# A decoder layer on one core: the causal mask as four whole-array products inside the scores' entry, MLP weights last in the first transfers, and a new order

**Profiler page.** The page is one execution under the profiler, slowest core; times in us unless marked ns, Lnnn a source line. Parts: engine busy times, 40 slices in busy tenths (PEclk is TensorE's granted clock), DMA queues, the critical chain, the costliest instruction groups (busy, mean ns, idle before and its releaser), DMA issues.

```text
span 305.7 us, 9493 instructions
## 1 busy us (share of the span) xinstructions
PE 286.7 (94%) x3813; PEld 230.2 (75%) x3832; DVE 241.6 (79%) x696; ACT 215.3 (70%) x469; POOL 91.5 (30%) x187
## 2 busy tenths in 40 slices
PE   6779999999999999999999999999999999979885
PEld 6657889778787788786878877878877768746664
DVE  2419999864665427969899789998999999999992
ACT  2517689677678787768857868879687687866364
POOL 7302033310201025710561323334454242453100
PEclk9979999999999999999999999999999999999999
DMA  7970010100000000100110000101001010000001
GB/s 231 416 283 2 1 39 10 29 19 6 32 2 2 3 19 18 36 2 19 36 38 19 18 2 19 38 22 32 19 20 36 17 38 3 18 19 19 17 3 51
DMA packets 8683, 12.67 MB, mean 41 GB/s; under 512 B 1088, under 2 KB 7232, under 8 KB 8384
## 3 DMA queue, kind: packets, MB, share of 16 engines
q1 hardware_dynamic: 7488, 10.23, 9.8%
q10 hardware_dynamic: 1152, 1.85, 1.6%
HBM read 9.97 MB, written 2.10 MB: 39 GB/s over the span
## 4 chain that ended last, share of the span: by engine, by line
PE 73%; DVE 8%; ACT 7%; DMA 5%; issue 3%; SPq 2%; POOL 1%; DVEq 0%; ACTq 0%
PE psum L616 22%; PE psum L622 15%; PE psum L628 12%; PE psum L644 6%; PE psum L669 6%; PE psum L653 5%; PE psum L661 5%; DMA xin<-in_xs 5%; ACT hr L534 2%; PE psum L635 2%; ACT hT L539 1%; SPq L198 1%; ACT expB L507 1%; ACT th L524 1%; DVE negmax L1052 1%
## 5 line engine op out<-in xcount | busy, mean ns | idle before, releaser
L1052 DVE TENSOR_REDUCE negmax<-psum 128x16 f32<-128x1024 f32 x16 | 19.5, 1219 | 17.7 <-PE psum L644 17.7
L669 PE MATMUL psum<-wgu_q,xqT 128*128 128x512 bf16 x109 | 28.3, 379 | 3.7 <-ACT xqT L518 1.9
L311 POOL TENSOR_SCALAR probB<-expB,hi_all 128x1024 f32<-128x1024 f32 x16 | 18.0, 1122 | 33.8 <-ACT expB L507 33.8
L669 PEld LDWEIGHTS psum<-wgu_q,xqT 128*128 128x128 bf16 x128 | 11.6, 98 | 12.3 <-ACT xqT L518 1.9
L534 ACT ACTIVATE hr<-hh,codedc,hsc 128x1024 f32<-128x1024 f32 x16 | 19.8, 1235 | 1.5 <-DVE hsc L1247 1.3
L306 POOL TENSOR_TENSOR x1b<-x,vectors_sb 128x256 f32<-128x256 f32 x16 | 11.7, 732 | 28.9 <-DVE x L1139 18.8
L661 PEld LDWEIGHTS psum<-vB,probB 128*64 128x64 f32 x512 | 16.2, 138 | 5.0 <-issue 2.0
L628 PE MATMUL psum<-ident,probA 128*128 128x128 f32 x128 | 19.6, 281 | 0.0
L661 PE MATMUL psum<-vB,probB 128*64 128x34 f32 x512 | 18.0, 225 | 1.5 <-POOL probB L311 1.5
L507 ACT ACTIVATE expB<-psum 128x1024 f32<-128x1024 f32 x16 | 16.4, 1027 | 4.0 <-PE psum L644 3.9
L316 POOL TENSOR_SCALAR vepsD<-mvD 128x1 f32<-128x1 f32 x16 | 5.8, 360 | 43.4 <-DVE mvD L1126 43.4
(11 more groups left out here) (153 smaller groups left out, 826.6 us busy)
## 6 DMA issues: line engine op xcount, KB each, us to landing
xin<-in_xs SPq DMA_DIRECT2D x16, 128.0 KB, 2.1
wgu_f<-in_wgu SPq DMA_DIRECT2D x1, 2048.0 KB, 14.1
out<-fin SPq DMA_DIRECT2D x16, 128.0 KB, 1.7
ctx_sb<-in_ctxT SPq DMA_DIRECT2D x14, 128.0 KB, 2.1
...
```

What stands on the lines that cost most here:

```text
L311: pool.tensor_scalar(probB(n)[:], expB(n)[:], hi_all[:, n:n + 1], E_LO, ALU.min, ALU.max)\
L669: last = pe.matmul(bank(k), x[:, c, :], wgu_q[:, c, f0:f0 + HALF], start=(c == 0), stop=(c == CC - 1))
L1052: dve.tensor_reduce(negmax(n)[:].rearrange("p (r m) -> p r m", r=PC), score_rows(SC_A[n]), AX.X, ALU.max, negate=True)\
```

**Old kernel.**

| what | value |
|---|---|
| median of 3 runs | 309.13 us (307.77 to 309.27) |
| the profiled execution's own time | 307.53 us |
| its span in the profile | 305.7 us |
| TensorE products busy | 286.7 us, 94% |
| TensorE weight loads busy | 230.2 us, 75% |
| VectorE busy | 241.6 us, 79% |
| ScalarE busy | 215.3 us, 70% |
| GpSimd busy | 91.5 us, 30% |
| mean granted TensorE clock | 0.994 |
| moved by DMA | 12.67 MB |

**Computes.**

```python
x = x + self_attention(layernorm(x), Wq, Wk, Wv, Wo)        # 16 heads of 16, causal mask
x = x + cross_attention(layernorm(x), ctx, mask, ...)       # clip, key mask, softmax, layernorm of the delta
x = x + ffn(layernorm(x), w_gate_up, w_down)                # BitLinear: weights ternary, activations 8 bits
# x, ctx: (32, 64, 256) float32; w_gate_up (2048, 256), w_down (256, 1024)

att = jnp.einsum('bhqd,bhkd->bhqk', q, k) / jnp.sqrt(jnp.float32(D))
att = jnp.where(causal, att, -jnp.inf)
att = jax.nn.softmax(att, axis=-1)
...
scale = jnp.clip(jnp.mean(jnp.abs(w)), EPS, None)           # one scale for each weight matrix
wq = jnp.clip(jnp.round(w / scale), -1.0, 1.0) * scale
```

**Change tried.** The mask of a tile is four products of the whole 128x128 identity with the mask tile, one for each bank, instead of eight products of 64x64 corners. It is no longer an entry of its own: mask, first half and second half of the scores are one entry, which waits for one copy of k. The first transfers put x tiles 2 to 5 ahead of the MLP weights, and context tile 2 goes to ScalarE's queue. The buffer `bvT`/`bv_sides` lies in a ring of the MLP. Some semaphores that the new order makes needless are gone and a few are added. All four lists of entries and all bank tables are new. Weight sums, mask building and quantising have other places in their lists, and the filler products at the end are 175 instead of 142.

```diff
             load("wo1", w_sb["wo1"], wo1)
+            load_x(2)
             load("wq2", w_sb["wq2"], wq2)
-            load_x(2)
-            load_x(3)
+            for n in (3, 4, 5):
+                load_x(n)
             load("wgu", wgu_f, wgu)
             load("wdn", wdn_f, wdn)
-            sp.dma_start(ctx_sb(2)[:], ctxT[2]).then_inc(ctx_loaded[2], 16)
...
-            do_ldx(4); do_ldx(5); do_ldc(3); do_ldx(6); do_ldx(7); do_ldx(8); do_ldc(4); do_ldx(9); do_ldx(10)
+            do_ldc(3); do_ldc(4); do_ldx(6); do_ldx(7); do_ldc(5); do_ldx(8); do_ldc(6); do_ldx(9); do_ldc(7)
...
             def masks(banks):
-                for j, k in enumerate(banks):
-                    r = S * (j % 2)
-                    for b in range(NB):
-                        last = pe.matmul(bank(k, CC * P)[b * S:(b + 1) * S, :], identb[r:r + S, r:r + S],
-                                         causal_q[r:r + S, :], start=True, stop=False, skip_group_check=True,
-                                         tile_position=(r, b * S))
+                for k in banks:
+                    last = pe.matmul(bank(k, CC * P), identb[:], causal_q[:], start=True, stop=False,
+                                     skip_group_check=True)
                 return last
...
-            def do_mask(n):
-                masks(SC_A[n])
-
-            def do_scores0(n):
+            def do_scores(n):
                 pe.wait_ge(sems["kbd0_ready"], n + 1)
-                pe.wait_ge(sems["kbd1_ready"], n + 1)
-                pe.wait_ge(sems["qT_ready"], n + 1)
-                scores(SC_A[n], qT(n), kbd(n), 0, False)
-
-            def do_scores1(n):
-                scores(SC_A[n], qT(n), kbd(n), 1, False)\
-                    .then_inc(sems["scores1_done"], 1)
+                [masks(SC_A[n]), scores(SC_A[n], qT(n), kbd(n), 0, False), scores(SC_A[n], qT(n), kbd(n), 1, False)][-1]\
+                    .then_inc(sems["scores_done"], 1)
...
-            do_statsA(2); do_statsA(3); do_mvA(2); do_mvA(3); do_statsA(4); do_xnA(2); do_negmax(0); do_xnA(3)
+            do_statsA(0); do_mvA(0); do_statsA(1); do_mvA(1); do_xnA(0); do_xnA(1); do_statsA(2); do_mvA(2)
...
+            do_statsA(3); do_xnA(2); do_mvA(3); do_statsA(4); do_mvA(4); do_statsA(5); do_xnA(3); do_mvA(5)
+            do_negmax(0); do_sub1(0); do_sub0(0); do_xnA(4)
+            dve.wait_ge(s_w["wgu"], 16)
+            weight_sum(wgu_f[:, 0], AX.X, 0)
...
+            do_rsumA(0); do_negmax(1); do_onA(0); do_sub1(1); do_sub0(1)
...
             hold_clock(17, 6)
             do_down(12)
-            hold_clock(41, 6)
-            do_xq_t(14); do_up0(14); do_up1(14); do_xq_t(15)
-            hold_clock(26, 6)
-            pe.wait_ge(sems["h0_done"], 15); do_up0(15); pe.wait_ge(sems["h1_done"], 15); do_up1(15); do_h_t(13)
-            hold_clock(17, 6)
-            do_down(13)
-            hold_clock(11, 6)
-            pe.wait_ge(sems["h1_done"], 16); do_h_t(14)
+            hold_clock(66, 6)
+            do_xq_t(14); do_up1(14); do_up0(14); do_h_t(13); do_xq_t(15)
+            hold_clock(15, 6)
+            do_down(13); pe.wait_ge(sems["h1_done"], 15); do_up0(15); pe.wait_ge(sems["h0_done"], 15); do_up1(15)
+            hold_clock(47, 6)
+            do_h_t(14)
             hold_clock(15, 7)
-            do_down(14); do_h_t(15)
+            do_down(14); pe.wait_ge(sems["fin_ready"], 15); do_h_t(15)
             hold_clock(15, 7)
             do_down(15)
```

More of the change, by code:

```diff
@@ L53 @@
[L53 to L71, removed]
+XT_A = (1, 3, 2, 6, 7, 0, 1, 1, 2, 6, 2, 0, 1, 6, 1, 3)
+QK_1 = (0, 1, 6, 0, 7, 7, 7, 6, 2, 4, 5, 5, 7, 5, 0, 4)
+V_1 = (1, 3, 7, 6, 0, 4, 7, 6, 1, 2, 4, 7, 4, 0, 1, 7)
+SC_A = tuple(score_set(*k) for k in ((4, 1), (0, 1), (2, 1), (2, 1), (1, 1), (0, 1), (1, 1), (1, 1), (0, 1), (4, 1), (0, 1), (0, 1), (0, 1), (2, 1), (0, 1), (0, 1)))
+PT_0 = (5, 0, 2, 2, 5, 0, 4, 1, 2, 4, 5, 1, 6, 6, 4, 1)
@@ new lines @@
+PT_1 = (4, 1, 3, 7, 4, 4, 5, 7, 3, 2, 4, 0, 0, 6, 5, 0)
+PV_A = (5, 1, 1, 7, 6, 4, 6, 2, 3, 6, 5, 4, 6, 1, 4, 4)
+OT_A = (5, 1, 6, 7, 4, 0, 5, 2, 3, 5, 5, 4, 0, 1, 7, 3)
+Y_A = (5, 1, 6, 6, 6, 6, 5, 6, 3, 5, 5, 4, 0, 1, 7, 0)
+XT_B = (7, 6, 0, 0, 0, 0, 1, 0, 2, 4, 4, 1, 2, 5, 2, 2)
+Q_2 = (7, 0, 7, 0, 1, 0, 3, 7, 0, 0, 4, 1, 2, 4, 2, 2)
+K_2 = (2, 3, 6, 6, 7, 1, 1, 3, 0, 1, 5, 5, 7, 6, 3, 4)
+V_2 = (0, 0, 0, 0, 6, 0, 0, 3, 7, 6, 7, 6, 6, 7, 0, 5)
+SC_B = tuple(score_set(*k) for k in ((2, 1), (1, 1), (1, 1), (0, 1), (0, 1), (0, 1), (3, 1), (0, 1), (0, 1), (0, 1), (0, 1), (0, 1), (0, 1), (0, 1), (0, 1), (0, 1)))
@@ new lines @@
+PV_B = (1, 1, 6, 4, 7, 0, 0, 7, 6, 5, 6, 5, 5, 4, 5, 2)
+OT_B = (1, 1, 6, 6, 7, 0, 7, 7, 6, 5, 6, 4, 5, 4, 5, 2)
+Y_B = (6, 6, 6, 4, 5, 0, 7, 7, 6, 5, 0, 4, 4, 4, 5, 5)
+XQT = (6, 0, 2, 5, 6, 3, 6, 6, 1, 4, 6, 6, 4, 7, 0, 5)
+UP_0 = ((6, 2), (5, 6), (0, 7), (2, 1), (6, 5), (0, 1), (1, 4), (6, 4), (3, 0), (7, 5), (7, 6), (4, 6), (4, 7), (0, 1), (2, 4), (0, 1))
+UP_1 = ((4, 3), (7, 0), (1, 5), (4, 5), (0, 1), (1, 3), (6, 2), (7, 5), (2, 6), (7, 6), (0, 1), (7, 5), (0, 1), (7, 4), (0, 1), (2, 4))
@@ L74, in decoder_layer @@
+H_T = (5, 6, 3, 7, 0, 4, 7, 4, 6, 5, 1, 4, 2, 7, 0, 0)
+DOWN = (6, 7, 6, 7, 0, 4, 7, 6, 6, 6, 1, 2, 2, 7, 0, 0)
+W_SUM = 0
+BV_T = 4
+BV_Y = 4
 def decoder_layer(nc, xs, ctxT, mask, wq1, wk1, wv1, wo1, wq2, wk2, wv2, wo2, vectors, wgu, wdn,
@@ L132, in decoder_layer @@
         fin = ring("fin", [P, C])
-        bvT, bv_sides = sb("bvT", [P, CC, P]), sb("bv_sides", [P, 2, P])
+        bvT, bv_sides = (hr(0)[:, k * C:(k + 1) * C].rearrange("p (c t) -> p c t", c=CC) for k in range(2))
         psum = ctx.enter_context(nc.psum_tensor("psum", [P, 8 * BANK], F32))
@@ L172, in decoder_layer @@
         names = """
[L173 to L182, removed]
+            statsA mvA vepsA rstdA xnA_ready xn_t_A xnT_A_ready k1_done kbd0_ready v1_done v1_00_ready
+            v1_01_ready v1_10_ready v1_11_ready scores_done negmax_ready sub0_done sub1_done expA0_done
+            expA1_done p_t_0 p_t_1 pT0_ready pT1_ready pvA_done rsumA_ready onA_ready o_t_A oTA_ready
+            yA_done x1_ready statsB mvB vepsB rstdB xnB_ready xn_t_B xnT_B_ready q2_done qbd00_ready
+            qbd01_ready k2_done kT0_ready kT1_ready v2_done v2_a_ready v2_b_ready stB_done expB_done
+            clip_done pvB_done rsumB_ready onB_ready o_t_B oTB_ready yB_done yD_ready statsD mvD vepsD rstdD
+            uD_ready x2_ready statsC mvC vepsC rstdC xcC_ready amax_ready xclip_ready xrecip_ready sx_ready
+            xmul_ready sx2_ready xr_ready xq_t xqT_ready up0_done tanh0_done u0_done h0_done hmax0_done
+            up1_done tanh1_done u1_done h1_done hmax1_done hs1_done hs2_done hs3_done hs4_done hr_done h_t
+            hT_ready down_done fin_ready""".split()
         sems = {n: sem(n) for n in names}
@@ L259, in _, with causal_mask, first_ones @@
             pool.wait_ge(s_const, 1)
-            def mask_and_first_ones():
-                for z in (causal_q, vA(0), vA(1)):
-                    pool.memset(z[:], 0.0).then_inc(s_pchain, 1)
+            def causal_mask():
+                step(pool.memset(causal_q[:], 0.0))
+                for b in range(NB):
+                    v = causal_q[b * S:(b + 1) * S, :].rearrange("q (h k) -> q h k", k=S)
+                    ins = pool.affine_select(out=v, in_=v, compare_op=ALU.is_ge, fill=-BIG, base=0,
+                                             pattern=[[0, 2 * P // S], [-1, S]], channel_multiplier=1)
+                    if b == 0:
+                        step(ins)
+                ins.then_inc(s_causal, 1)
+                pool.wait_ge(s_causal, 1)
+            def first_ones():
+                for n in range(2):
+                    pool.memset(vA(n)[:], 0.0).then_inc(s_pchain, 1)
                     done[0] += 1
                 pool.wait_ge(s_pchain, done[0])
-                for b in range(NB):
-                    v = causal_q[b * S:(b + 1) * S, :].rearrange("q (h k) -> q h k", k=S)
-                    step(pool.affine_select(out=v, in_=v, compare_op=ALU.is_ge, fill=-BIG, base=0,
-                                            pattern=[[0, 2 * P // S], [-1, S]], channel_multiplier=1))
                 for n in range(2):
@@ L359, in _ @@
+            do_x1b(13); do_vepsC(11); do_vepsD(12); do_rstdC(11); do_rstdD(12); do_vepsB(14); do_clip(13)
+            do_rstdB(14); do_vepsB(15); do_rstdB(15); do_x1b(14); do_vepsD(13); do_rstdD(13); do_vepsC(12)
+            do_rstdC(12); do_x1b(15); do_vepsC(13); do_rstdC(13); do_clip(14); do_clip(15); do_vepsD(14)
+            do_rstdD(14); do_vepsD(15); do_rstdD(15); do_vepsC(14); do_rstdC(14); do_vepsC(15); do_rstdC(15)
         @block.scalar
@@ L370, in _ @@
             load("wo2", wo2)
-            act.dma_start(ctx_sb(1)[:], ctxT[1]).then_inc(ctx_loaded[1], 16)
+            for n in (1, 2):
+                act.dma_start(ctx_sb(n)[:], ctxT[n]).then_inc(ctx_loaded[n], 16)
             act.wait_ge(s_const, 1)
@@ new lines, in _ @@
```

(132 more changed lines are left out.)

510 lines of the change are left out of this document (173 added, 337 removed).

**Predicted.** TensorE, busy 94% of the span, was taken to bound the kernel. 309.1 + 0.7 (mask) - 3.0 (start) - 0.3 (middle) + 0.3 (end) = 306.8 us, range 302.8 to 311.0 us.

**Outcome.** New time over old: 0.9719, so faster.

| | before | changed |
|---|---|---|
| median of 4 runs | 309.20 us (307.77 to 311.73) | 300.60 us (300.29 to 301.68) |
| ratio | | 0.9719, 95% interval 0.9652 to 0.9787 |
| span of the profiled execution | 305.7 us | 298.8 us |
| TensorE products busy | 286.7 us, 94% | 283.9 us, 95% |
| mean granted TensorE clock of the profiled execution | 0.994 | 1.000 |

The change makes the kernel 8.6 us faster.

The account below looks back on a forecast made before the run.

Parts of the forecast that it names:

- the start: First 30 us: with x tiles 2 to 5 ahead of the MLP weights, the late-tile chain goes; 3.0 us gained.
- I take 3.0 us of the 5.3: Start, 10 to 30 us: idle 1.9 and 2.1 us plus 1.3 us for the clock; 3.0 us taken as gained.
- The 2.3 us: Start: the part of the 5.3 us not counted as gained, because VectorE waits for weights ahead of the second tile's maximum.
- the sum: Whole kernel: 309.1 + 0.7 (mask) - 3.0 (start) - 0.3 (middle) + 0.3 (end) = 306.8 us.
- the one chain that ended last: Start: x tile 4's transfer, behind both MLP weights, ends at 21.9 us; VectorE's first maximum follows that tile's statistics.
- forecast 0.7 us slower: Mask on TensorE: four whole-array products per tile instead of eight corner products; 0 to 1.7 us more, put at 0.7.
- the bound of 1.7 us: Mask on TensorE: 64 products at 0.130 us each take at most 8.3 us, against 6.6 us before.
- The middle and the end: 80 to 240 us: 0.3 us gained by spreading VectorE's work; 240 to 306 us: 0.3 us lost in the last two tiles.
- The rival: 20 to 30 us: second tile's softmax starves TensorE, taking back 3.0 us; end 2.4 us longer: 312 us; slower given 0.19.

**Why the prediction was wrong: the start was undersized.**

**The main cause.** The kernel is faster because the 3 MB of MLP weights no longer go ahead of x tiles 4 and 5 in the first transfers. With this new order alone the kernel before takes 302.6 instead of 309.8 us; with the old order put back into the changed kernel it takes 308.7 us, ratio 0.998 to the kernel before. That it was the start was forecast. Its size was not.

**The step that failed: "I take 3.0 us of the 5.3" for the start.** The forecast counted 4.0 us of TensorE's idle time between 10 and 30 us and 1.3 us for the clock, then took 2.3 us off because VectorE would wait for the weights instead. The new transfers alone gave 7.2 us by the medians (6.3 us by the ratio, 0.0205 of 309 us).
- The 2.3 us should not have come off. With the new transfers alone TensorE was busy for all of 10 to 30 us at the full clock, and the maximum over the scores of the last tile, in VectorE's list, began at 172.3 instead of 177.6 us: the whole 5.3 us.
- The 1.9 us of idle time up to 15.5 us were in the sum, but put down to the wrong wait. The forecast followed the one chain that ended last, through x tile 4 on VectorE; these 1.9 us were a wait for context tile 1, with half clock behind it. With only VectorE's wait for tile 4 moved out of the way, the kernel took 307.7 instead of 308.5 us, no difference, and the first maximum came at 22.2 instead of 22.7 us. With the new transfers both waits went, and it came at 16.9 us.
- The clock was priced from a single profiled execution at 0.994, as 1.3 us. The kernel before has a median granted clock of 0.989 over 26 executions, the changed kernel 1.000 in all four: 0.011 x 309 us = 3.4 us for the whole change, an estimate. The executions of the kernel before bear this out, 307 to 309 us at 0.994 and 310 to 312 us at 0.982. At an equal clock of 0.994 the new transfers alone leave 303.5 us (one execution) against a median of 307.7 us (seven): about 4 us are the waits themselves. No run held the clock and kept the waits.

How the clock fell: in the trace of the kernel before TensorE was idle for 1.9 us up to 15.5 us, and the granted clock was 0.50 (1.2 GHz) from 17 to 20 us. In the changed kernel TensorE was busy 9.9 of the 10 us from 10 to 20 us and the clock stayed at 1.00 (2.4 GHz). An idle stretch of 1.7 us up to 22.8 us in the kernel before was not followed by a fall. The Trainium skill, "TensorE: Matmul & The Clock Gate", section "What's actually happening", says that the throttled state is the default and that activity releases it; the trace agrees in direction: the clock fell after the idle 1.9 us and was back at 1.00 from 21 us on, after TensorE had been busy since 16 us.

Why context tile 1 came late: it was issued at 4.3 us on ScalarE's queue in the kernel before, and held TensorE until 15.5 us; with only the transfer order changed its product started at 13.8 us without a wait. On ScalarE's queue nothing had changed ahead of it, only context tile 2 was added behind it; the transfers that moved were on SyncE's queue. The Trainium skill, "DMA: Bandwidth & Descriptors", section "Queues, rings and completion order", says that each DMA engine takes turns between the queues for which it has work, a packet at a time. That fits, but no run changed only one queue's packets, so the mechanism is argued and not shown.

**The mask: forecast 0.7 us slower.** TensorE's busy time for it rose by 3.1 us, 6.6 to 9.7, more than the bound of 1.7 us that the forecast took from the MLP's products of the same width: that bound was wrong. The price in time is small: with the corner products put back the changed kernel took 300.65 instead of 300.60 us by the medians, and 0.9 us less in the span of one profiled pair (297.9 against 298.8 us). So the 0.7 us is neither shown nor refuted, and if it is right that is luck, since the busy time behind it was not. The forecast took TensorE's time as the kernel's, because TensorE is 94% busy; at most 0.9 of the 3.1 us came back. Which wait takes up the rest was not found.

**One stretch of scores: left out of the sum.** Mask and scores joined in the kernel before gave 305.6 instead of 309.8 us, ratio 0.988. The same 512 products took 11.5 instead of 14.5 us of busy time. With transfers and whole-array masks as well, the old lists gave 302.3 us, by the medians no better than the transfers alone (302.6 us). Their profiles do differ: the last maximum began at 169.9 instead of 172.3 us. So part of this gain seems to add to that of the transfers and to be hidden in the medians by the clock, which differed from execution to execution in both; the size is open.

**The middle and the end: forecast a wash.** The middle gained nothing: 2.7 us idle against 2.3 us. At an equal granted clock of 1.000 the old lists with all the other parts have a span of 298.3 us (one execution) and the new lists 298.8 us, so the new order is not faster by itself. It goes with a steadier clock. The old lists with the new transfers, in eight executions of two kernels, had 0.987 to 1.000, only one of them 1.000, and took 300.1 to 305.4 us. The new lists with the new transfers, in eight executions of two kernels, had 0.999 or 1.000 in all and took 299.7 to 301.7 us. In the one profile of the old lists that shows such a fall late, the granted clock is 0.50 from 270 to 272 us, near the end, where the new order also has more filler products. The forecast had no term for this. No run changed the end or its fillers alone, so what keeps the clock up is not shown.

**The rival** was that VectorE, waiting for the weights ahead of the second maximum, would starve TensorE from 20 to 30 us. VectorE did wait for them, until 20.2 us, and the second maximum came at 24.8 us; but TensorE was busy 9.9 of those 10 us, since the first tile's chain had already fed it.
